# Statistics and dynamic weights moved into the setup, and the group loop written out

**Trace summary.** The page is one execution under the profiler, slowest core; times in us unless marked ns, Lnnn a source line. Parts: engine busy times, 40 slices in busy tenths (PEclk is TensorE's granted clock), DMA queues, the critical chain, the costliest instruction groups (busy, mean ns, idle before and its releaser), DMA issues. The chain is left out here.

```text
span 4178.2 us, 76672 instructions
## 1 busy us (share of the span) xinstructions
PE 3558.6 (85%) x24952; PEld 1103.2 (26%) x24952; DVE 3176.8 (76%) x3195; ACT 728.8 (17%) x788; POOL 2187.6 (52%) x1158
## 2 busy tenths in 40 slices
PE   3865799999999959996767649999999999599948
PEld 2222122222222214442223212222222222244413
DVE  5768688888888857776356868888888888477665
ACT  1366000000000021111323730000000000321114
POOL 3373677777778732220005627777878777322100
PEclk9887899999999979998879869999999999799969
DMA  5877999999999940000777969999999998310027
GB/s 151 212 286 273 285 314 310 315 311 315 315 316 311 315 165 24 25 22 0 206 198 208 339 231 311 323 307 313 315 311 318 314 314 271 124 29 23 0 47 233
DMA packets 293722, 940.07 MB, mean 225 GB/s; under 512 B 47240, under 2 KB 80080, under 8 KB 292176
## 3 DMA queue, kind: packets, MB, share of 16 engines
q1 hardware_dynamic: 292720, 937.67, 70.3%
q10 hardware_dynamic: 864, 0.54, 0.1%
HBM read 749.21 MB, written 153.41 MB: 216 GB/s over the span
## 5 line engine op out<-in xcount | busy, mean ns | idle before, releaser
L1558 DVE SCALAR_TENSOR_TENSOR arena<-ps,arena 128x1024 f32<-128x1024 f32 x1536 | 1791.2, 1218 | 282.8 <-PE ps L1165 220.0
L802 POOL TENSOR_TENSOR arena<-arena 128x1024 f32<-128x1024 f32 x768 | 1664.8, 2187 | 570.8 <-PE ps L1191 324.3
L1191 PE MATMUL ps<-arena,wq 128*32 128x512 f32 (+1 forms) x10752 | 1317.0, 600 | 0.0
L1165 PE MATMUL ps<-arena,sel 108*128 108x512 bf16 (+1 forms) x3072 | 839.8, 384 | 55.7 <-DMA arena<-product_splits 34.5
L1165 PEld LDWEIGHTS ps<-arena,sel 108*128 108x128 bf16 (+1 forms) x3072 | 205.4, 97 | 956.5 <-DVE arena L1558 569.4
L1234 PE MATMUL ps<-arena,conv1T 128*128 128x512 f32 x768 | 352.2, 621 | 121.6 <-POOL arena L469 100.3
L1191 PEld LDWEIGHTS ps<-arena,wq 128*32 128x32 f32 (+1 forms) x10752 | 272.4, 109 | 673.3 <-issue 619.6
L959 ACT ACTIVATE arena<-ps 128x512 f32<-128x512 f32 x128 | 76.5, 597 | 2069.7 <-PE ps L1191 2069.7
L1234 PE MATMUL ps<-arena,conv2T 128*128 x768 | 353.0, 620 | 29.2 <-DVE arena L1599 29.2
L464 POOL TENSOR_TENSOR arena<-arena 128x576 f32<-128x576 f32 x32 | 47.8, 1495 | 507.6 <-DVE arena L464 498.0
L1632 DVE TENSOR_TENSOR X<-ps,X 32x512 f32 x256 | 273.4, 1068 | 10.4 <-PE ps L1257 6.4
(11 more groups left out here) (179 smaller groups left out, 2458.4 us busy)
## 6 DMA issues: line engine op xcount, KB each, us to landing
arena<-offset_halves SPq DMA_DIRECT2D x768, 512.0 KB, 7.2
arena<-padded_images SPq DMA_DIRECT2D x1024, 164.8 KB, 5.5
padded_images<-arena SPq DMA_DIRECT2D x128, 528.0 KB, 5.4
arena<-padded_images SPq DMA_DIRECT2D x128, 494.2 KB, 6.3
arena<-in_x_dram SPq DMA_DIRECT2D x88, 384.0 KB, 8.9
arena<-arena SPq DMA_DIRECT2D x64, 438.4 KB, 7.8
offset_splits<-arena SPq DMA_DIRECT2D x32, 768.0 KB, 4.0
X<-in_x_dram SPq DMA_DIRECT2D x11, 2048.0 KB, 10.9
```

Source lines behind the costliest of these rows:

```text
L802: po.tensor_tensor(A[x % NA], cf[t % NCF], window(1 + kind, b, tap), ALU.mult)\
L1165: last = nc.tensor.matmul(banks(2 * (n % RING) + h), sel[0:k_rows, tap, b % GP, :], st[kind][e][0:k_rows, PX1 * h:PX1 * h + PX1], start=Tr ...
L1191: last = nc.tensor.matmul(rows(banks(6 + b % 2))[C * q:C * q + C], weights, source, start=of_unit < 2, stop=of_unit >= NITEMS // GB - 2)
L1558: stt(out=A[x % NA], in0=rows(banks(2 * (n % RING), 2)), scalar=0.0, in1=window(1 + kind, b, tap), op0=ALU.max, op1=ALU.mult).then_inc(dve ...
```

**Timings so far.**

| | before |
|---|---|
| median of 3 | 4181.64 us |
| profiled execution, its own time | 4180.09 us |
| span of the profile | 4178.2 us |
| PE busy | 3558.6 us (85%) |
| DVE busy | 3176.8 us (76%) |
| POOL busy | 2187.6 us (52%) |
| ACT busy | 728.8 us (17%) |
| DMA q1, share of 16 engines | 70.3% |

**Task.**

```python
# x: (8, 32, 128, 128) float32
x = x + L0(gn(x))   # dynamic depthwise 3x3: wk = sigmoid(mean(x) @ w1.T + b1), y = conv(x, wk) + bias,
                    #   (x - y) * fscale * x + y
x = x + L1(gn(x))   # deformable 3x3 convolution, offsets from a 3x3 convolution, clipped to [-1, 1]
x = x + L2(gn(x))   # Haar transform, depthwise 3x3, 1x1, 3x3, GELU, inverse transform
x = x + L3(gn(x))   # sign(x + move0) * binarised 3x3 weights, PReLU, plus 1x1 skip convolution
# gn: (v - mean) / sqrt(var + 1e-5) over the 128x128 pixels of each channel of each image
```

**Modification.** The loop over g is written out twice. X is loaded in eighths instead of quarters; all eight of group 0 are issued at the start, seven of the eight of group 1 during layer 3 of group 0 and one behind its last output. In group 1's own layer 3 no rows are loaded and no statistics taken any more (the loop took them there too, unused). Of group 0's statistics, six eighths are taken ahead of the weight blocks and two between them. S exists twice, so that a block can be spread while the one before is turned. The statistics' end (mean, deviation, the dynamic-weight product, `means` and `moments`) is issued amid the setup. `arena` is laid out anew, so that the row stacks can be loaded once the seven blocks are turned (`blocks_turned`) instead of at the setup's end (`setup_act` 4). Left out of the diff: counts of constants, the same loop edits of other engines, and `statistics` at its old place.

```diff
@@ -145,6 +145,7 @@
 
 
         ARENA = 26352
+        RING0 = GB * (NSTK * R0 + 2) * W
         arena = sb("arena", [P, ARENA])
         cut = [0]
 
...
@@ -188,14 +179,28 @@
         shift16 = [take(C * 3 // 2).bitcast(bf16) for _ in range(3)]
         w3T = take(3 * TAPS * P // 2).bitcast(bf16).rearrange("p (a b c) -> p a b c", a=3, c=P)
 
+        assert cut[0] <= ARENA - RING0, cut[0]
+        nat_def = take(C, TAPS)
+        nat_w3 = take(C * TAPS)
+        S = [take(TAPS, P) for _ in range(2)]
+        sg3 = take(C * TAPS)
+        wc3 = take(C * TAPS)
+        bw3 = take(C * TAPS)
+        res3 = take(C * TAPS)
+        lo3 = take(C * TAPS)
+        hi3 = take(C * TAPS // 2).bitcast(bf16)
+        mid3 = take(C * TAPS // 2).bitcast(bf16)
+
         cut[0] = 0
-
-        ring0 = take(GB, NSTK * R0 + 2, W)
-        stk0 = [ring0[:, :, R0 * n:R0 * n + R0 + 2, :] for n in range(NSTK)]
         sq = [take(R0, W) for _ in range(2)]
         q = [take(R0, W) for _ in range(2)]
         y = q
         r = [take(R0, W) for _ in range(2)]
+        GAP0 = cut[0]
+        cut[0] = ARENA - RING0
+
+        ring0 = take(GB, NSTK * R0 + 2, W)
+        stk0 = [ring0[:, :, R0 * n:R0 * n + R0 + 2, :] for n in range(NSTK)]
 
 
         cut[0] = 0
@@ -229,12 +234,14 @@
 
         cut[0] = 0
         sgn = [take(SFLAT // 2).bitcast(bf16).rearrange("p (a b) -> p a b", b=LW3) for _ in range(NSGN)]
-
+        pr = [take(R0, W) for _ in range(2)]
+
+        assert cut[0] <= GAP0 <= ARENA - RING0 - 2 * PX0
+        cut[0] = GAP0
+        ost = [take(R0, W) for _ in range(2)]
+        nr = [take(R0, W) for _ in range(2)]
         sgnk = [[take(SFLAT // 2).bitcast(bf16).rearrange("p (a b) -> p a b", b=LW3) for _ in range(GB)]
                 for _ in range(NSGN)]
-        pr = [take(R0, W) for _ in range(2)]
-        nr = [take(R0, W) for _ in range(2)]
-        ost = [take(R0, W) for _ in range(2)]
 
         ps = ctx.enter_context(nc.psum_tensor("ps", [P, 8 * BANK], fp32))
 
@@ -247,7 +254,7 @@
 
         whole = [banks(4, 2), banks(6, 2)]
 
-        XPARTS = 4
+        XPARTS = 8
         XR = H // XPARTS
 
 
@@ -439,7 +446,7 @@
         FIN_STEPS = (2, 4)
         ADD_STEPS = (3, 5)
         STATS_STEPS = (6, 7)
-        STATS_AFTER = (6, 7, 10, 11, 13, 14)
+        STATS_AFTER = (4, 6, 8, 10, 12, 14, 15)
         IMG_LOADS = 1 + 4 + 4
 
 
...
@@ -501,7 +508,7 @@
                              x_g[group, :, XR * W * k:XR * W * k + XR * W].rearrange("g p (h w) -> (g p) h w", w=W))\
                   .then_inc(x_loaded[k], 16)
 
-            for k in range(XPARTS - 1):
+            for k in range(XPARTS):
                 load_rows(k, slice(0, 1))
             sy.wait_ge(consts_made, VEC_CLEARED)
             for dst, src in loads:
@@ -521,14 +528,14 @@
                 sy.sem_inc(cor_stored[u], COR0)
                 for k in range(2):
                     sy.sem_inc(stk_stored[k][u], STK0)
-            with sy.Fori(0, NG) as g:
-
-                sy.wait_ge(o_ready, 2 + N0 * g)
-                load_rows(XPARTS - 1, ds(g, 1))
+            for g in range(NG):
+
+                if g:
+                    load_rows(XPARTS - 1, slice(g, g + 1))
 
                 for i in range(N0):
                     if i == 0:
-                        sy.wait_ge(setup_act, 4)
+                        sy.wait_ge(blocks_turned, NTURN)
                         hold(sy, x_loaded[0], 16 * (g + 1))
                     if i == N0 - 1:
                         hold(sy, pads_ready, 2 * g + 1)
@@ -680,10 +687,8 @@
                     if i + 2 < N3:
                         stack_signs(i + 2)
                     store_output(i)
-                    if i % 2 and i // 2 < XPARTS - 1:
-                        load_rows(i // 2, ds(1 - g, 1))
-            for k in range(XPARTS - 1):
-                sy.wait_ge(x_loaded[k], 16 * (NG + 1))
+                    if g + 1 < NG and i < XPARTS - 1:
+                        load_rows(i, slice(g + 1, g + 2))
             for u in range(2):
                 sy.wait_ge(out_stored[u], OUT0 + 16 * N0 // 2 * NG)
 
...
@@ -845,7 +851,8 @@
             for n, (_, _, dst) in enumerate(turned):
                 taps = dst.shape[1]
                 ac.wait_ge(blocks_turned, n + 1)
-                src = ps[:, 0:taps * P].rearrange("p (t c) -> p t c", c=P)
+                at = n % 2 * 4 * BANK
+                src = ps[:, at:at + taps * P].rearrange("p (t c) -> p t c", c=P)
                 if n == 0:
                     for b in range(GB):
                         lo = C * b
@@ -853,6 +860,11 @@
                     last.then_inc(blocks_copied, 1)
                     continue
                 ac.activation(dst, src, ACT.Copy).then_inc(blocks_copied, 1)
+            def deviation(s):
+                ac.wait_ge(mv_ready, s + 1)
+                ac.activation(std[:, :], mv[:, 1:2], ACT.Sqrt, bias=v(V_EPS)).then_inc(std_ready, 1)
+
+            deviation(0)
             ac.wait_ge(blocks_turned, NTURN + 1)
             ac.activation(pwT, ps[:, 0:P], ACT.Copy).then_inc(blocks_copied, 1)
             ac.wait_ge(blocks_turned, NTURN + 2)
@@ -864,18 +876,15 @@
             ac.activation(conv1T[:, :, :, :], ps[:, 0:3 * BANK].rearrange("p (y k c) -> p y k c", k=WK, c=P), ACT.Copy)\
               .then_inc(setup_act, 1)
 
-            def deviation(s):
-                ac.wait_ge(mv_ready, s + 1)
-                ac.activation(std[:, :], mv[:, 1:2], ACT.Sqrt, bias=v(V_EPS)).then_inc(std_ready, 1)
-
             ac.sem_inc(sq_ready, 1)
             ac.sem_inc(off_biased, 2)
             ac.sem_inc(c1_ready, 1)
             ac.sem_inc(gel_ready, 4)
             ac.sem_inc(acc_ready, 2)
-            with ac.Fori(0, NG) as g:
-
-                deviation(LAYERS * g)
+            for g in range(NG):
+
+                if g:
+                    deviation(LAYERS * g)
                 ac.wait_ge(norm_ready, LAYERS * g + 1)
                 ac.wait_ge(dynb_ready, g + 1)
                 ac.activation(wk[:, :], dyn[:, :], ACT.Sigmoid).then_inc(wk_ready, 1)
@@ -1029,11 +1038,12 @@
         def _(pe):
             for n, (used, view, dst) in enumerate(turned):
                 pe.wait_ge(blocks_filled, n + 1)
-                if n:
-                    pe.wait_ge(blocks_copied, n)
+                if n > 1:
+                    pe.wait_ge(blocks_copied, n - 1)
                 taps = dst.shape[1]
                 for t in range(taps):
-                    last = nc.tensor.transpose(ps[:, t * P:(t + 1) * P], S[:, t, :], ident[:, :])
+                    at = n % 2 * 4 * BANK + t * P
+                    last = nc.tensor.transpose(ps[:, at:at + P], S[n % 2][:, t, :], ident[:, :])
                 last.then_inc(blocks_turned, 1)
             pe.wait_ge(w_loaded, W_ALL)
             pe.wait_ge(blocks_copied, NTURN)
@@ -1055,6 +1065,18 @@
                                         shift16[k][0:C], w3T[0:C].rearrange("p e (y x) c -> p e y x c", x=3)[:, :, :, k, 0:C],
                                         start=k == 0, stop=k == 2)
             last.then_inc(perms_turned, 1)
+
+            def means(g):
+                pe.wait_ge(l0_step, L0_STEPS * g + 1)
+                nc.tensor.matmul(banks(7)[0:3 * C, 0:GB], rep3[:, :], mb[:, :], start=True, stop=True)\
+                  .then_inc(padm_ready, 1)
+                pe.wait_ge(avg_ready, g + 1)
+                for t in range(TAPS):
+                    last = nc.tensor.matmul(ps[:, 6 * BANK + t:6 * BANK + t + 1], w1T[:, t, :], avg[:, :],
+                                            start=True, stop=True)
+                last.then_inc(dyn_ready, 1)
+
+            means(0)
             nc.tensor.transpose(ps[:, 0:P], nat_pw, ident[:, :]).then_inc(blocks_turned, 1)
             pe.wait_ge(blocks_copied, NTURN + 1)
             for t in range(TAPS):
@@ -1080,16 +1102,10 @@
             pe.sem_inc(fin_ready, 1)
             pe.sem_inc(idwt_ready, 4)
             pe.sem_inc(conv3_done, 3)
-            with pe.Fori(0, NG) as g:
-
-                pe.wait_ge(l0_step, L0_STEPS * g + 1)
-                nc.tensor.matmul(banks(7)[0:3 * C, 0:GB], rep3[:, :], mb[:, :], start=True, stop=True)\
-                  .then_inc(padm_ready, 1)
-                pe.wait_ge(avg_ready, g + 1)
-                for t in range(TAPS):
-                    last = nc.tensor.matmul(ps[:, 6 * BANK + t:6 * BANK + t + 1], w1T[:, t, :], avg[:, :],
-                                            start=True, stop=True)
-                last.then_inc(dyn_ready, 1)
+            for g in range(NG):
+
+                if g:
+                    means(g)
                 pe.wait_ge(l0_step, L0_STEPS * g + 3)
                 for b in range(GB):
                     lo = C * b
@@ -1288,6 +1304,10 @@
                 nc.vector.bn_stats(bnst[:, ds(c, 1), :].rearrange("p a b -> p (a b)"),
                                    X[:, ds(c * 4 + PADR, 4), :].rearrange("p h w -> p (h w)")).then_inc(bn_ready, 1)
 
+            for n in range(XPARTS - 2):
```

(94 more changed lines are left out.)

**After the run.** The kernel now needs 0.91% less time.

| | before | after |
|---|---|---|
| median | 4181.52 us (4 executions) | 4144.45 us (4 executions, 4136.79 to 4148.76) |
| profiled execution, its own time | 4180.09 us | 4136.79 us |
| span of the profile | 4178.2 us | 4135.0 us |
| mean granted TensorE clock | 0.922 | 0.924 |

The ratio is 0.9909 with a 95% interval of [0.9891, 0.9926]: 37 us faster by the medians.

What follows compares the result with a forecast made beforehand. The main stages were taken as bound by PE and DVE and unchanged; savings at four seams, 12.5 + 8 + 5 + 2 = 27.5 us off 4181.6, gave 4154 us, with a range of 4142 to 4168 us.

Steps and rivals of the forecast that it cites:

- Setup, forecast 12.5 us: Setup before layer 0: shorter block stretch and no wait or statistics at its end, less added costs; net 12 to 13 us saved.
- the 9 us: Setup's seven blocks: with two matrices DVE should need about 18 us for the stretch from 32.53 to 60.12, 9 less.
- The 6.5 us of load wait and statistics at the setup's end: Setup's end: the 1.7 us wait for the last rows and 4.84 us of statistics go.
- The products for the dynamic weights and the table load: Setup chain: PE's products ahead of two transposes that used to overlap DVE work, and a returning ScalarE table load, cost 3 us.
- layer 0 keeps the setup's gain: Layer 0: row stacks, whose loading fills it, are released earlier too, so the setup's saving should last.
- Boundary, forecast 8 us: Between groups: load issued some 4 us earlier and half as long, half the statistics gone, less overlap with output stores; 8 us saved.
- Layer 3 of group 1, forecast 5 us: Group 1's 16 output tiles: useless row loads delay output stores, DVE waiting 8.21 instead of 3.51 us; 5 us, all saved.
- Layer 3 of group 0, forecast 2 us of uncertain sign: Group 0's layer 3: the row loads stay, smaller but seven instead of three; 2 us saved, sign uncertain.
- The delays that the prediction feared on the other side: Rows and statistics delay setup, loads starve group 0's layer 3 stores; with instruction fetches, near 4195 us; chance of slower 0.02.
- the main stages "stay as they are": The main stages, bound by PE and DVE, keep their times; the change acts only at four seams between them.
- the loop's turn alone, 4 us at the boundary: Group boundary: with the loop written out, the load is issued some 4 us earlier.

**Why the prediction came out as it did.**

The forecast was 4154 us, 27.5 us less than before, from four terms: setup 12.5, boundary between the groups 8, layer 3 of group 1 5, layer 3 of group 0 2 us. The kernel took 4144.45 us, 37 us less. Timed again it took 4144.99 us, 34 us less than the kernel before beside it (ratio 0.993 [0.9911, 0.9948], that is 22 to 37 us).

The main cause of the outcome. Four savings show with nearly the same size in both profiles of the kernel after, and together they make 34 and 32 us. The setup ends at 89.9 and 91.8 us instead of 101.9. The boundary takes 22.2 and 22.3 us instead of 30.1. Group 1's output tiles take 96.0 us both times instead of 101.3. These three were forecast and make 25.3 and 23.2 us. The fourth was not: the 32 statistics at the end of layer 2, the same instructions in the same small loop, take 19.1 us in both groups instead of 23.8 and 23.2, which is 8.9 us. Where the loop over the groups was written out on all engines and nothing else changed, this saving appeared too, and the kernel took 4155.73 us against 4179.21, a ratio of 0.995 [0.9932, 0.9967]. Of these 23.5 us 8.9 are the statistics, 3.4 the boundary and 2.3 TensorE's pause ahead of layer 2's matmuls; most of the others show in one profile as a layer 0 that is 7.1 and 4.3 us shorter, with faster row loads (279 instead of 250 GB/s in the same 60 us). The totals do not follow the stages closely: the new setup on top of the written-out loop moved the total by only 4.0 us although its stage is 11.5 us shorter.

Setup, forecast 12.5 us: near in size, 12.1 and 10.1. The terms inside were off both ways. The seven blocks gained 7.2 us, not 9, and start 1.3 us later, because more rows now go ahead of the weights. The reading behind the 9 us was wrong as well: spreading and turning did not hold each other up in the kernel before, as VectorE was busy without a gap in that stretch, 13.1 us with copies and 14.8 us with six parts of statistics. The gain is four of these parts, 9.9 us, taken while the weights load, less slower copies (14.6 us) and 0.9 us of waits. The 6.5 us of load wait and statistics at the setup's end went as forecast. The products for the dynamic weights and the table load, put at a cost of 3 us, cost 0.4 us net in one profile and 2.3 in the other. The Trainium skill, "ScalarE: Activation LUTs", section "What ACT_TABLE_LOAD costs", gives a table load as about 1283 ns; the trace has 1.28 us. That layer 0 keeps the setup's gain is not contradicted: group 0's took 106.2 to 112.7 us in five profiles with the new setup and 102.7 to 114.8 us in six with the old one.

Boundary, forecast 8 us: right, 7.9 and 7.8. Its parts were shown one by one. Writing out SyncE's loop alone saves 3.1 us (27.0 against 30.1), with the load issued 0.5 instead of 4.7 us after the last addition; half the load and half the statistics save 4.7 us more (26.9 against 22.2 with all else the same).

Layer 3 of group 1, forecast 5 us: right, 5.3. With the unused loads and statistics put back the stage took 102.4 us and a wait of 8.05 us for an output store returned. In all profiles it took 96.0 us in the three without them and 98.8 to 103.5 in the eight with them.

Layer 3 of group 0, forecast 2 us of uncertain sign: the pair of profiles shows 6.9, but the stage took 100.1 to 105.6 us in eight profiles with the old loads and 98.7, 99.1 and 102.6 in three with the new. With the old loads put back in the kernel after it was 100.5. A gain of 1 to 2 us fits; it is not shown. The delays that the prediction feared on the other side stayed small: the blocks start 1.3 us later, and VectorE's longest wait for an output store in this stage was 6.3 us in the first profile after, against 9.5 us before.

The step that failed is the first sentence, that the main stages "stay as they are". Writing the loop out was priced at the loop's turn alone, 4 us at the boundary, and the end of layer 2 at nothing. It gave 8.9 us, which is nearly all that the sum was short of: 27.5 and 8.9 make 36.4 us. A row of the kernel before could have warned: there the 31 statistics of this loop take 22.79 us, 0.74 us each, while eight of the same statistics in the setup take 4.84 us, 0.61 each. The range held the time for its width, not for knowing of this.

What stays open. Why the small loop is slow in some programs is not known. It was slow in the kernel before, with SyncE's loop alone written out, and with two reductions added in each group; it was fast with everything written out and also, with the loop kept, with five reductions added. So it is not the loop over the groups as such. This also answers why a pause of 5.1 us per group, added to the looped kernel, left its time at 4179.27 us: the statistics gave back 8.9 of the 10.2 us. The same 3.5 us pause of TensorE in layer 2 was followed by a fall of the granted clock in one profile and not in another, which moves single stages by several microseconds from execution to execution. The mean clock of all executions was 0.9224 after and 0.9228 before, so it does not account for the gain. Of the 23.5 us of the written-out loop some 9 are left unexplained; with pauses added they were not seen again (4170.40 us, layer 0 at 109.7 and 109.6 us). Why rows move at 279 GB/s in one kernel and 250 in the other, with the DMA engines full in both, is not known either.

**What to carry to other kernels.**

Price the stretches between the main stages by their own rows, the last load, the half of the statistics behind it, the loop's turn, and compare stage by stage: here the forecasts of three such stretches held within 2.5 us even when the total did not follow them. When an unchanged stage gets shorter, look for the same instructions at another pace before blaming the clock: here 32 equal instructions in a small loop took 19.1 or 23.8 us, in both groups of every profile alike. Where one unchanged stage still differs between two groups of the same execution (layer 2 without these statistics, 468.6 and 464.3 us before), the difference is the noise of every change, and it belongs in the range. A gain of 5 us in a kernel whose executions differ by 15 us is shown by the stage's timeline, not by the total.

**What was not expected of the hardware.**

The same hardware loop of 32 statistics ran at 0.60 us per turn in some kernels and at 0.74 us in others; three more instructions per group ahead of it were enough to change that, and with it a pause of 5.1 us, twice, cost nothing that could be seen in 4180 us. A DMA stream that fills the engines carried 237 to 279 GB/s in layer 0 with the same transfers. Writing out a loop of two turns, whose bodies last 2 ms each, made the kernel 0.5% faster [0.9932, 0.9967], while its turn itself takes 3 to 4 us.
